# Normalising the second half of the tokens in transposed layout, by rows, from the transposed input

### What is the reference?

```python
xn = layernorm(x)                                 # over the features, eps 1e-5
# attention over the 4 batches at each feature position
q = transpose(xn, (2, 0, 1)); prob = softmax(q @ q.T / sqrt(1024))
s = xn + transpose(prob @ q, (1, 2, 0))
# gated feed-forward with 4-bit weights, H = 1024, I = 2752
g = silu(down(silu(xn @ Wg.T) * (xn @ Wu.T)))
out = x + s * g
```

### What was edited?

The tiles of the second half are no longer normalised in their natural layout. The statistics are still taken there, for 10 tiles in steps 3 to 7 and for six in steps 12, 16 and 20, and the roots in two halves, in steps 7 and 22. In steps 8 and 24 the means and inverse roots of eight tiles are broadcast into `wide`, four groups of four transposes by TensorE turn them into rows, and ScalarE copies three of the four rows out of PSUM (the fourth is read there). The x jobs load blocks of the transposed input `xt`, VectorE normalises a block with the rows in four operations at the end of the step before the job, and the normalised blocks are stored to xnsc in the job's step. The x jobs move to every fourth step from 11 to 39; ScalarE now makes the casts of all of them. The staging buffers before step 40 go from 6 to 4, since the rows take the place of two, and `wide` shares its memory with `blk`.

```diff
-ROOTS_AT = 8
-NORM_AT = {8 + 2 * i: (16 + 2 * i, 17 + 2 * i) for i in range(8)}
-XJOB_AT = {s: (2 + i // 4, i % 4) for i, s in enumerate([s for s in SPARE if s >= 24][-8:])}
+STAT_AT = {3: {3: 16}, 4: {3: 17}, 5: {5: 18}, 6: {0: 19, 1: 20, 3: 21, 5: 22}, 7: {0: 23, 1: 24, 3: 25},
+           12: {4: 26, 5: 27}, 16: {4: 28, 5: 29}, 20: {4: 30, 5: 31}}
+STAT_FIRST = 26
+ROOTS_AT = {7: 0, 22: 1}
+WIDE_AT = {8: 0, 24: 1}
+ROWS_AFTER = [(0, "p4"), (1, "p7"), (1, "p2"), (1, "p3")]
+XJOB_AT = {s: (2 + i // 4, i % 4) for i, s in enumerate(s for s in SPARE if s >= 10 and PASS[s][1])}
...
-ACT_JOB_AT = {s: jobs_at(s)[0] for s in range(8, 40) if jobs_at(s) and (PASS[s][1] or s not in XJOB_AT)}
+ACT_JOB_AT = {s: jobs_at(s)[0] for s in range(8, 40) if jobs_at(s)}
...
-NSLOT = 6
+NSLOT = 4
...
-    return 3 if s == 0 else 6 if s < 24 else 6 + s % 2
+    return 3 if s == 0 else 6 if s < 40 else 6 + s % 2
...
# SyncE
+                if not kp:
+                    sp.wait_ge(rows_done, 4 * (tp - 1))
                 if n:
-                    old = ("x", 2 + (n - 1) // 4, (n - 1) % 4)
...
+                    blocks_used(("x", 2 + (n - 1) // 4, (n - 1) % 4), r)
+                sp.wait_ge(stat, 32 + 2 * min(16, STAT_FIRST - 16 + 2 * n))
+                sp.dma_start(blk[:, r, :, :], xt[tp // 2, kp + 4 * r, :, 2 * (tp % 2):2 * (tp % 2) + 2, :]).then_inc(blk_in[r], 16)
...
-                if s + 1 in XJOB_AT and s not in XJOB_AT:
+                if s + 2 in XJOB_AT:
                     for r in (0, 1):
-                        load_blocks(("x",) + XJOB_AT[s + 1], r)
+                        load_blocks(("x",) + XJOB_AT[s + 2], r)
...
                 for c in jobs_at(s):
+                    if c[0] == "x":
+                        sp.wait_ge(n_made, 4 * x_number(c) + 4)
+                        for r in (0, 1):
+                            sp.dma_start(xnsc[...], blk[:, r, :, :]).then_inc(x_stored[r], 16)
                     for o in X_ORDER:
                         store_stage(c, o)
...
# ScalarE, in the step after WIDE_AT
+            def row_copy(k, g):
+                act.wait_ge(rows_done, 4 * k + g + 1)
+                a_.activation(rows[g], ps[:, 7, :], ACT.Copy).then_inc(rows_in, 1)
...
+                if s - 1 in WIDE_AT:
+                    row_copy(WIDE_AT[s - 1], 1)
+                if s > 2:
+                    sil_a(s - 1)
+                if s - 1 in WIDE_AT:
+                    row_copy(WIDE_AT[s - 1], 2)
                 if job:
                     c_high(job, 5)
...
# VectorE
+            def normalise(c, i):
+                n, a = x_number(c), i % 2
+                if i == 0:
+                    dve.wait_ge(rows_in, 3 * (c[1] - 1))
+                    for r in (0, 1):
+                        dve.wait_ge(blk_in[r], 16 * n + 16)
+                elif i == 3:
+                    dve.wait_ge(rows_done, 4 * (c[1] - 1))
+                if i >= 2:
+                    dve.wait_ge(n_made, 4 * n + i - 1)
+                row = rows[i] if i < 3 else ps[:, 7, :]
+                v_.tensor_tensor(blk[:, :, a, :], blk[:, :, a, :], row.unsqueeze(1).to_broadcast([P, 2, CH]),
+                                 ALU.subtract if i < 2 else ALU.mult).then_inc(n_made, 1)
...
+                if s in WIDE_AT and slot == 0:
+                    wide_rows(WIDE_AT[s])
+                if s + 1 in XJOB_AT and slot == 5:
+                    for i in range(4):
+                        normalise(("x",) + XJOB_AT[s + 1], i)
...
# TensorE, behind the products of ROWS_AFTER; half_tile of the second half's tiles is gone
+            def row_group(k, g):
+                pe.wait_ge(wide_made, 2 * k + 2)
+                if g:
+                    pe.wait_ge(rows_in, 3 * k + g)
+                elif k:
+                    pe.wait_ge(n_made, 16 * k)
+                for i in range(4):
+                    ins = t_.transpose(ps[:, 7, i * P:(i + 1) * P], wide[:, g // 2, 4 * (g % 2) + i, :], id32[:, :])
+                ins.then_inc(rows_done, 1)
...
-                    if half_tile_at(s, name):
-                        half_tile(*half_tile_at(s, name))
+                    if rows_at(s, name):
+                        row_group(*rows_at(s, name))
```

More of the change, by code:

```diff
@@ L79, with rows_at @@
 SPARE = [s for s in range(4, 40) if PASS[s][0] % 2]
-STAT_AT = {3: {0: 16, 3: 17}, 4: {0: 18, 1: 19, 2: 20, 3: 21, 5: 22}, 5: {5: 23}, 6: {0: 24, 1: 25, 3: 26, 5: 27},
-           7: {0: 28, 1: 29, 3: 30, 5: 31}}
-ROOTS_AT = 8
-NORM_AT = {8 + 2 * i: (16 + 2 * i, 17 + 2 * i) for i in range(8)}
-XJOB_AT = {s: (2 + i // 4, i % 4) for i, s in enumerate([s for s in SPARE if s >= 24][-8:])}
+STAT_AT = {3: {3: 16}, 4: {3: 17}, 5: {5: 18}, 6: {0: 19, 1: 20, 3: 21, 5: 22}, 7: {0: 23, 1: 24, 3: 25},
[5 more added lines that the diff above has]
+XJOB_AT = {s: (2 + i // 4, i % 4) for i, s in enumerate(s for s in SPARE if s >= 10 and PASS[s][1])}
 GRAM_AT = {NSTEP + s: i for i, s in enumerate(SPARE[:16])}
 SOFTMAX_AT = NSTEP + SPARE[16]
[L90 to L97, removed]
+def rows_at(s, name):
+    for g, (n, behind) in enumerate(ROWS_AFTER):
+        if s - n in WIDE_AT and name == behind:
+            return WIDE_AT[s - n], g
     return None
@@ L122 @@
 NG = len(EARLY_OPS)
-NORM_DVE = [0, 1, 2, 3, 4, 8, 9, 10, 11, 14, 15] + list(range(16, 32))
+NORM_DVE = [0, 1, 2, 3, 4, 8, 9, 10, 11, 14, 15]
 NORM_ACT = [5, 6, 7, 12, 13]
@@ L176 @@
 for _n, _s in enumerate(STAGE_AT):
-    _k = NALL if _s in MORE_AT else NSLOT
+    _k = NALL if _s in MORE_AT else NSLOT if _s < 40 else 6
     SLOT.append((SLOT[-1] + 1) % _k if SLOT and SLOT[-1] + 1 <= _k else 0)
@@ L192 @@
 ACT_CUT = [0, 1, 2, 4, 7, 9, 11]
-SOON_CUT = [0, 8, 13, 18, 18, 18, 18]
+X_CUT = [0, 1, 1, 2, 5, 7, 11]
 W_CUT = {5: [0, 0, 0, 1, 2, 3, 5], 8: [0, 0, 0, 1, 2, 3, 8], 13: [0, 0, 3, 5, 6, 6, 13], 4: [0, 0, 0, 0, 0, 0, 4],
@@ L282, in build @@
         junk_v, junk_a = carve(140, 1, BF16), carve(141, 1, BF16)
+        rows = [carve(168, 2), carve(170, 2), carve(140, 2)]
         yb = [carve(144 + 4 * i, 4) for i in range(4)]
@@ L288, in build @@
         blk = carve(176, 8).rearrange("p (r a t) -> p r a t", r=2, a=2)
+        wide = carve(176, 8).rearrange("p (k i m) -> p k i m", k=2, i=8)
         gram_in = carve(176, 8).rearrange("p (n t) -> p n t", n=NB)
@@ L366, in build @@
         xe_done = sem("xe_done")
-        xs_out = [sem(f"xs_out{i}") for i in range(18)]
+        xs_out = [sem(f"xs_out{i}") for i in range(16)]
         et_done = sem("et_done")
@@ L374, in build @@
         e_lo = sem("e_lo")
+        wide_made = sem("wide_made")
+        rows_done = sem("rows_done")
+        rows_in = sem("rows_in")
+        n_made = sem("n_made")
+        x_stored = [sem("x_stored0"), sem("x_stored1")]
         blk_in = [sem("blk_in0"), sem("blk_in1")]
@@ L498, in tile_bank @@
         def tile_bank(tt, hh):
-            return 4 + (2 * tt + hh) % 4 if tt < 16 else 7
+            return 4 + (2 * tt + hh) % 4
         block = ctx.enter_context(nc.Block())
@@ L507, in load_nat, with blocks_used @@
                 h, n, q = tokens(tt)
[L508 to L512, removed]
                 sp.dma_start(nat[nat_slot(tt)], x[n, h * CH + q * P:h * CH + (q + 1) * P, :]).then_inc(nat_in[nat_slot(tt)], 16)
+            def blocks_used(c, r):
+                sp.wait_ge(x_stored[r], 16 * x_number(c) + 16)
+                sp.wait_ge(t_made, 4 * JOB[c] + (4 if r else 2))
+                sp.wait_ge(c_lo, lo_count(c, 2 if r else 0))
             def load_stat(tt):
@@ L519, in load_stat @@
                     sp.wait_ge(e_lo, NG * 7)
-                else:
-                    sp.wait_ge(stat, 32 + 2 * (tt - 18) + 2)
+                elif tt < STAT_FIRST:
+                    sp.wait_ge(stat, 32 + 2 * (tt - 18) + 2)
+                else:
+                    k = (tt - STAT_FIRST) // 2
+                    blocks_used(("x", 2 + k // 4, k % 4), tt % 2)
                 sp.dma_start(nat[nat_slot(tt)], x[n, h * CH + q * P:h * CH + (q + 1) * P, :]).then_inc(nat_in[nat_slot(tt)], 16)
@@ L548, in load_blocks @@
                 n = x_number(c)
-                for tt in range(tp * 8, tp * 8 + 8) if n else range(16, 32):
-                    sp.wait_ge(xs_out[nat_slot(tt)], 16 * nat_use(tt) + 16)
+                if not kp:
+                    sp.wait_ge(rows_done, 4 * (tp - 1))
                 if n:
-                    old = ("x", 2 + (n - 1) // 4, (n - 1) % 4)
-                    sp.wait_ge(t_made, 4 * JOB[old] + (4 if r else 2))
-                    sp.wait_ge(c_lo, lo_count(old, 2 if r else 0))
-                sp.dma_start(blk[:, r, :, :], xnsc[tp // 2, kp + 4 * r, :, 2 * (tp % 2):2 * (tp % 2) + 2, :]).then_inc(blk_in[r], 16)
+                    blocks_used(("x", 2 + (n - 1) // 4, (n - 1) % 4), r)
+                sp.wait_ge(stat, 32 + 2 * min(16, STAT_FIRST - 16 + 2 * n))
+                sp.dma_start(blk[:, r, :, :], xt[tp // 2, kp + 4 * r, :, 2 * (tp % 2):2 * (tp % 2) + 2, :]).then_inc(blk_in[r], 16)
             def load_scl(w, tile):
```

(108 more changed lines are left out.)

### What does the profiler show before the change?

The page is one execution under the profiler, slowest core; times in us unless marked ns, Lnnn a source line. Parts: engine busy times, 40 slices in busy tenths (PEclk is TensorE's granted clock), DMA queues, the critical chain, the costliest instruction groups (busy, mean ns, idle before and its releaser), DMA issues.

```text
span 2497.8 us, 30206 instructions
## 1 busy us (share of the span) xinstructions
PE 2409.7 (96%) x11214; PEld 1106.2 (44%) x11214; DVE 1605.4 (64%) x2752; ACT 1006.2 (40%) x1145; POOL 83.4 (3%) x72
## 2 busy tenths in 40 slices
PE   2789999999999999999999999999999999999999
PEld 1434444444444444444444444444444444444444
DVE  8888777668988858778877886665422432431431
ACT  8876777777878433543444422110010000000001
POOL 0000000000000000000000000000010011001011
PEclk7899999999999999999999999999999999999999
DMA  6856675657766795556645644248767767777764
GB/s 241 259 197 209 207 239 186 206 173 257 243 239 214 267 344 193 186 189 231 209 178 196 212 168 140 101 156 330 300 260 314 303 257 282 298 284 289 299 261 164
DMA packets 172126, 579.51 MB, mean 232 GB/s; under 512 B 17648, under 2 KB 42912, under 8 KB 154188
## 3 DMA queue, kind: packets, MB, share of 16 engines
q1 hardware_dynamic: 136716, 289.21, 34.1%
q10 hardware_dynamic: 35264, 288.37, 30.0%
HBM read 388.76 MB, written 188.75 MB: 231 GB/s over the span
## 4 chain that ended last, share of the span: by engine, by line
PE 85%; DVE 6%; issue 3%; DMA 3%; ACT 2%; SPq 0%; POOL 0%; POOLq 0%; DVEq 0%; ACTq 0%
PE ps L1782 53%; PE ps L1927 31%; DMA arena<-in_x 2%; ACT arena L764 1%; PE ps L1855 1%; DVE arena L1304 1%; DMA arena<-xnsc 1%; DVE st L1229 1%; PE ps L1736 1%; DVE arena L1278 1%; DVE arena L1393 1%; DVE arena L1235 0%; ACT arena L777 0%; DVE arena L1568 0%; DVE arena L1446 0%
## 5 line engine op out<-in xcount | busy, mean ns | idle before, releaser
L1782 PE MATMUL ps<-arena 128*128 128x512 f16 x7152 | 1558.8, 380 | 24.1 <-DVE arena L1563 9.1
L1782 PEld LDWEIGHTS ps<-arena 128*128 128x128 f16 x7152 | 701.0, 98 | 869.3 <-issue 15.1
L1927 PE MATMUL ps<-arena 128*128 128x512 f16 x3696 | 797.9, 379 | 0.0
L764 ACT ACTIVATE arena<-arena,bias_t 128x2048 f32<-128x2048 f32 (+3 forms) x288 | 525.0, 1829 | 77.5 <-DMA arena<-in_dn 66.7
L1927 PEld LDWEIGHTS ps<-arena 128*128 128x128 f16 x3696 | 361.6, 98 | 436.1
L1393 DVE TENSOR_TENSOR arena<-arena 128x512 f16<-128x512 f32 x364 | 243.3, 684 | 8.4 <-ACT arena L926 7.2
L1190 ACT ACTIVATE arena<-arena,e_d 128x512 f32<-128x512 f32 x48 | 34.6, 721 | 424.3 <-DVE arena L1701 219.4
L974 ACT ACTIVATE arena<-ps,gate_back 128x512 f32<-128x512 f32 x84 | 57.1, 680 | 302.1 <-PE ps L1782 302.0
L733 POOL TENSOR_TENSOR arena<-arena 128x512 f32<-128x512 f32 x64 | 81.4, 1279 | 2401.1 <-DMA arena<-in_xt 2092.7
L984 ACT ACTIVATE arena<-arena,gate_back 128x512 f32<-128x512 f32 x84 | 60.4, 719 | 178.3 <-DVE arena L1565 172.1
L1677 DVE SCALAR_TENSOR_TENSOR arena<-arena,sc 128x512 f32<-128x512 f32 x192 | 129.8, 745 | 0.0
(11 more groups left out here) (109 smaller groups left out, 1137.4 us busy)
## 6 DMA issues: line engine op xcount, KB each, us to landing
isc<-arena SPq DMA_DIRECT2D x308, 256.0 KB, 2.3
arena<-wdsc ACTq DMA_DIRECT2D x28, 2816.0 KB, 10.0
arena<-isc ACTq DMA_DIRECT2D x28, 2816.0 KB, 18.1
arena<-xnsc SPq DMA_DIRECT2D x48, 1024.0 KB, 8.5
wsc<-arena ACTq DMA_DIRECT2D x21, 1792.0 KB, 7.6
arena<-in_x SPq DMA_DIRECT2D x48, 512.0 KB, 6.0
arena<-in_gu ACTq DMA_DIRECT2D x43, 512.0 KB, 4.6
wdsc<-arena SPq DMA_DIRECT2D x77, 256.0 KB, 2.1
```

The source lines that it names most:

```text
L764: a_.activation(buf, src, ACT.Prelu, bias=bias_t[:, i:i + 1], scale=scale, alpha=alpha).then_inc(ramps, 1)
L1782: ins = t_.matmul(ps[:, bank, :], wreg[:, b, w, wa, k, :], xreg[:, j, o, k, xa, :], start=start and (k, wa, xa) == (0, 0, 0), stop=stop an ...
L1927: ins = t_.matmul(ps[:, bank, :], ring_w[b][:, k, wa, g, :], ring_i[b][:, k, xa, :], start=first and (k, wa, xa) == (0, 0, 0), stop=r not ...
```

### How long did it take before?

| | before |
|---|---|
| median of 3 runs | 2500.58 us (2497.26 to 2501.94) |
| the profiled execution's own time | 2499.58 us |
| its span | 2497.8 us |
| TensorE busy | 2409.7 us (96%) |
| VectorE busy | 1605.4 us (64%) |
| ScalarE busy | 1006.2 us (40%) |
| DMA, mean | 232 GB/s |
| share of TensorE in the chain that ended last | 85% |

### What was predicted before the run?

The prediction took TensorE as the limit where the change acts, so TensorE work that disappears shortens the kernel. Minus 18 us of gains plus 12 us of new waits made about 6 us less: 2494.5 us, range 2482 to 2508.

### Faster or slower?

New time over old: 1.0072, so slower.

| | before | after |
|---|---|---|
| median | 2499.22 us (2497.26 to 2501.94) | 2517.34 us (2515.76 to 2518.15) |
| ratio, 95% interval | | 1.0072 (1.006 to 1.0085) |
| span of the profiled execution | 2497.8 us | 2515.5 us |
| TensorE busy | 2409.7 us | 2405.8 us |
| TensorE waiting, 180 to 900 us | 9.5 us | 41.1 us |

The kernel became 18.1 us slower; before has one more run here than above.

The account below looks back on a forecast made before the run.

Parts of the forecast that it names:

- The stall by the queue: Steps 9 and 25: stores behind two loads delay the fifth cast; p7 next step waits 5 to 6 us, together 11.
- The row copies: Row groups' waits on ScalarE, which copies the rows out of PSUM: perhaps 1 us.
- VectorE is never full there: VectorE only changes in load: it loses 12.9 us of normalising and gains 39 us over some 30 steps.
- The transposes: On TensorE 128 transposes become 32; 96 fewer give back about 14.5 us, their waits about 1.3 us.
- The early statistics: Statistics leave steps 4 and 5, so of TensorE's 7.8 us of early waits about 2 us go.
- Minus 18: Sum of TensorE's gains: 14.5 us of transposes, 1.3 us of their waits, 2 us of early waits.
- Plus 12: Sum of new TensorE waits: 11 us for stalls in steps 9 and 25, perhaps 1 us for row groups.
- the strongest way to the other side: Steps 9 and 25: two loads land in turn, 17 us; each stall about 13.5 us, kernel about 2510 us.

### Why was the prediction wrong?

**The main cause.** The forecast was 2494.5 us (2482 to 2508), 6 us less than before; the kernel took 2517.34, 18.1 us more. The change took 96 transposes from TensorE and put three new delays before it, each set by what stands ahead in an engine or queue that works in a fixed order. Taken away together, these gave 30.9 us back (2517.34 to 2486.46 us), more than the 18.1 us by which the kernel had become slower. The prediction had all three at 12 us: 11 for the first, perhaps 1 for the second, nothing for the third. Those terms are the step that failed, the second and third above all. One by one: the SyncE queue held a step's stores behind two loads that had to wait for that step's end (15.5 us when the loads were issued behind the stores); a row copy stood behind three weight ramps on ScalarE (11.7 us when it was put ahead of them); six statistics in steps 12, 16 and 20 delayed VectorE's gating, the product of gate and up values that ScalarE's next casts read (6.3 us when they went back to steps 3 to 7).

**The stall by the queue: the waits right, their worth too small.** The prediction read from the diff that in steps 9 and 25 the queue would wait for the last row group, that with four staging buffers ScalarE's fifth cast of the step would wait for the first store to free its buffer, and that p7 of the next step would wait 5 to 6 us for the eviction of p4, 11 us in all. The trace has 5.16 and 6.00 us, 11.2 in all. That sum came out by luck, as three numbers below it were off and cancelled. The cast could begin 7.0 us after the loads' issue (279.70 to 286.67 us), not 11: the first store was issued 0.9 us behind the loads and did not wait for their landing, and landed 6.0 us later, not 2.3. (The loads are of 512 KB each; the row of 1024 KB that the prediction read covers 48 loads, of which 16 are these.) The cast and VectorE's work behind it took 3.3 us (to 290.01), not 2; and from the end of the step the slack is two products, 5.2 us, not three. 7.0 plus 3.3 less 5.2 is the 5.1 us seen. The kernel got back 15.5 us, as the matmuls behind these waits also ran slower (granted clock 0.86 in the 10 us behind the first, 0.85 in the 16 us behind the second), which the prediction had not counted.

**The row copies: mis-sized.** The prediction gave the waits for ScalarE's copies of the rows out of PSUM "perhaps 1 us". TensorE waited 4.38 us twice, and removing that gave 11.7 us, 8.8 of waits and the rest a lower clock behind them. What failed here: the order of ScalarE was not followed through the step. The second copy stood behind 6.05 us of ramps that need nothing of the rows; the row had been in PSUM since about 261.5 us and was copied at 270.38. With the copy ahead of the ramps the wait was zero and came up nowhere else.

**"VectorE is never full there": the step that was missing.** The prediction treated the moved statistics and the added operations as load that VectorE has room for. Busy shares do not answer that: VectorE was at 85% between 310 and 570 us (220.1 us of 260) and still came late, since ScalarE begins a step with casts that need VectorE's gating, and TensorE needs ScalarE's eviction of p2 about 10 us of ScalarE work later. The late statistics made it wait 2.0 us three times, each time behind a step with two of them; these waits vanished when the statistics went back. Six more waits of 1.1 us, two steps behind an x job, were not foreseen either. They did not change when VectorE's normalising was cut to an eighth of its columns, so that work is not their cause. The trace of that run shows a chain from the last product of a step, p3, through VectorE (the x job's last sum, 3.9 us of weight work, the gating) and ScalarE (casts and three ramps) to the eviction of p2. It takes 19.2 us where TensorE's step takes 18.1. Which link could be moved was not tested.

**The transposes: too large by a third.** The prediction took 96 of 128 from 19.3 us of busy time, 14.5 us. But in these traces each matmul starts before the one ahead of it has ended, so busy time counts the ends twice. In the trace before, the next product starts 0.43 to 0.46 us after a group of four transposes, not 0.60; 24 groups are worth 10.5 us.

**The early statistics: no gain.** Of TensorE's waits in the early steps, 2 us were to go. Between 180 and 260 us it waited 7.8 us before and 7.0 after.

**The sum.** Minus 18 was rather minus 12 (10.5 of transposes and some of their waits, 1 of the early steps). Plus 12 was rather plus 31, the worth of the three delays when undone together; minus 12 plus 31 is 19, near the 18.1 us measured. The 31 is measured; of the 12, only the 10.5 is counted apart from it. What the prediction called the strongest way to the other side, two loads that land one after the other (17 us), did not happen; other waits did. What is left nearly cancels: the six waits of 1.1 us stand against a gain that was not foreseen and not tested, as behind 900 us TensorE waited 7.3 us before and 0.5 after.

### What carries over to other kernels?

In kernels whose engines each work through a fixed order, cost a moved operation by the position it takes: write down for every new wait what stands ahead of it on the waiting engine and what stands behind it on the same queue, for the one step where it happens. A load that must wait for the end of a step does not belong ahead of that step's stores. A short copy that TensorE waits for belongs ahead of long work that nobody waits for, and a busy share well under the whole (85% for VectorE here) is no proof that an engine is on time.

### What did the runs show of the hardware?

A wait of a few microseconds can cost more than itself, through TensorE's clock. Behind the two waits of 4.38 us 24 matmuls took 7.25 and 6.29 us, and without these waits 5.34; the granted clock behind the first was 0.52 from 271 to 276 us and 1.00 in the next 5 us. The price is not fixed. A wait of 2.70 us in the run with the loads behind the stores was followed by 24 matmuls in 6.68 us, one of 2.71 us at the same place in the run with the early statistics by 24 in 5.34 us. Of three waits of 2.01 us in the changed kernel two cost nothing more, and behind the third (512.1 to 514.1 us) the granted clock was 0.72 for 4 us and 240 matmuls took 53.66 us, where in two other runs they took 51.97. In the stretch of 570 to 640 us the mean granted clock was 0.93 in the changed kernel and 1.00 with the three delays removed.

The rate at the full clock is 24 matmuls in 5.18 us from start to start (425.50 to 430.68 us before), 216 ns each. The Trainium skill, page "TensorE: Matmul & The Clock Gate", section "Wait — 56ns, not 53.3ns?", gives 215.7 ns at 512 columns at the full clock and 426.7 ns at the half; the trace agrees with the first. By the page's two figures, as an estimate, 1.9 us more for 24 matmuls would be 9 of them at the lower level.

The timeline row before that this rests on, with the two groups of transposes around it (start us, duration, line, count):

```profile
425.04 0.63 PE L1736 MATMUL ps<-id,arena 128*128 128x128 f32 x4 [0.30 <-ACT arena L931]
425.50 5.34 PE L1782 MATMUL ps<-arena 128*128 128x512 f16 x24
430.68 0.60 PE L1736 MATMUL ps<-id,arena 128*128 128x128 f32 x4
431.12 14.19 PE L1782 MATMUL ps<-arena 128*128 128x512 f16 x65
```
